# Weighted values summed by accumulating transposes, turned back afterwards, and head squares summed on the array

## The diff under test

Each 128-wide half of each block is now turned by an accumulating transpose, so the sum over h stands in PSUM with channels on the partitions (banks 6 and 7), after 32 transposes. No pair is added up beforehand on VectorE or GpSimd. VectorE copies both halves to SBUF and TensorE turns them back into bank 0; ScalarE squares both halves, and a matmul with a 128 x 8 matrix sums the squares of each head. That matrix has the value `D2**0.5 / (HD*(1-LAM_INIT)**2)` and the root's scale is now `qscale` (the square of `rstd` times `D2**-0.5`).

```diff
+C_HEAD = C_TRI + E * E
+C_ALL = C_HEAD + 8
+    c[q, C_HEAD + q // HD] = D2 ** 0.5 / (HD * (1.0 - LAM_INIT) ** 2)
...
@@ scalar
             act.wait_ge(pv_done, 1)
-            nc.scalar.activation(sq[:], ps[:, 0, 0:C].rearrange("p (h d) -> p h d", h=NH), ACT.Square,
-                                 scale=rstd[:, 1:2]).then_inc(sq_done, 1)
-            act.wait_ge(var_ready, 3)
-            nc.scalar.activation(rms[:], ssq[:], ACT.Sqrt, bias=cs[:, C_EPS:C_EPS + 1],
-                                 scale=1.0 / (HD * (1.0 - LAM_INIT) ** 2)).then_inc(root_kept, 1)
+            nc.scalar.activation(sq[:, 1, :], ps[:, 7, 0:T], ACT.Square).then_inc(sq_done, 1)
+            act.wait_ge(uT_kept, 1)
+            nc.scalar.activation(sq[:, 0, :], ps[:, 6, 0:T], ACT.Square).then_inc(sq_done, 1)
+            act.wait_ge(ssq_done, 1)
+            nc.scalar.activation(rms[:], ps[:, 4, 0:NH], ACT.Sqrt, bias=cs[:, C_EPS:C_EPS + 1],
+                                 scale=qscale[:, 0:1]).then_inc(root_kept, 1)
@@ gpsimd
-            link(weighted(14, prod[3][:, 0:BANK]))
-            nc.gpsimd.tensor_tensor(prod[3][:, 0:C], prod[3][:, 0:C], prod[3][:, C:2 * C], ALU.add).then_inc(pool_pv, 1)
+            weighted(14, prod[3][:, 0:BANK]).then_inc(pool_pv, 1)
@@ tensor
             def add_heads(sem, count, src, first=False, last=False):
                 pe.wait_ge(sem, count)
-                blocks = range(src.shape[-1] // C)
-                for h in blocks:
-                    ins = nc.tensor.matmul(ps[:, 0, 0:C], ident, src[:, h * C:(h + 1) * C],
-                                           start=first and h == 0, stop=last and h == blocks[-1])
+                for h in range(2):
+                    for c in range(KC):
+                        ins = nc.tensor.matmul(ps[:, 6 + c, 0:T], src[:, h * C + c * P:h * C + (c + 1) * P], ident,
+                                               is_transpose=True, start=first and h == 0, stop=last and h == 1)
                 return ins
 
             add_heads(pv_part, 1, prod[0][:, 0:BANK], first=True)
+            add_heads(pool_pv, 1, prod[2][:, 0:BANK])
             add_heads(pv_part, 2, prod[0][:, BANK:2 * BANK])
-            add_heads(pool_pv, 1, prod[2][:, 0:BANK])
             add_heads(pv_part, 3, prod[1][:, 0:BANK])
             add_heads(pool_pv, 2, prod[2][:, BANK:2 * BANK])
-            add_heads(pv_part, 4, prod[1][:, BANK:BANK + C], last=True).then_inc(pv_done, 1)
-            keep_clock(8, 3)
+            add_heads(pv_part, 4, prod[1][:, BANK:2 * BANK])
+            add_heads(pv_part, 5, prod[4][:, 0:BANK])
+            add_heads(pool_pv, 3, prod[3][:, 0:BANK], last=True).then_inc(pv_done, 1)
+            keep_clock(3, 3)
+            for c in range(KC):
+                pe.wait_ge(uT_kept, c + 1)
+                last = nc.tensor.transpose(ps[:, 0, c * P:(c + 1) * P], uT[:, c, :], ident)
+            last.then_inc(u_turned, 1)
+            for c in (1, 0):
+                pe.wait_ge(sq_done, 2 - c)
+                last = nc.tensor.matmul(ps[:, 4, c * 8:(c + 1) * 8], sq[:, c, :], cs[:, C_HEAD:C_ALL], start=True, stop=True)
+            last.then_inc(ssq_done, 1)
+            keep_clock(6, 3)
@@ vector
-            own = prod[1][:, 0:BANK]
-            weighted(4, ps[:, 2, :]).then_inc(vchain, 1)
-            weighted(6, own).then_inc(vchain, 1)
-            chain[0] += 2
-            dve.wait_ge(vchain, chain[0])
-            nc.vector.tensor_tensor(own, ps[:, 2, :], own, ALU.add).then_inc(pv_part, 1)
-            own = prod[1][:, BANK:BANK + C]
-            link(weighted(8, ps[:, 3, :]))
-            dve.wait_ge(pool_pv, 3)
-            link(nc.vector.tensor_tensor(own, ps[:, 3, 0:C], prod[3][:, 0:C], ALU.add))
-            nc.vector.tensor_tensor(own, ps[:, 3, C:2 * C], own, ALU.add).then_inc(pv_part, 1)
-
+            weighted(4, prod[1][:, 0:BANK]).then_inc(pv_part, 1)
+            weighted(6, prod[1][:, BANK:2 * BANK]).then_inc(pv_part, 1)
+            weighted(8, prod[4][:, 0:BANK]).then_inc(pv_part, 1)
+
+            dve.wait_ge(pv_done, 1)
+            nc.vector.tensor_copy(uT[:, 0, :], ps[:, 6, 0:T]).then_inc(uT_kept, 1)
             dve.wait_ge(sq_done, 1)
-            nc.vector.tensor_reduce(ssq[:], sq[:], AX.X, ALU.add).then_inc(var_ready, 1)
+            nc.vector.tensor_copy(uT[:, 1, :], ps[:, 7, 0:T]).then_inc(uT_kept, 1)
+            dve.wait_ge(u_turned, 1)
             dve.wait_ge(root_kept, 1)
```

More of the change, by code:

```diff
@@ L68 @@
 C_TRI = C_SEL + 64
-C_ALL = C_TRI + E * E
+C_HEAD = C_TRI + E * E
+C_ALL = C_HEAD + 8
 def constants():
@@ L163, in perceiver_layer @@
         lsum, lexp, nlam = sb("lsum", [P, 2]), sb("lexp", [P, 2]), sb("nlam", [P, 1])
-        sq, ssq, rms = sb("sq", [P, NH, HD]), sb("ssq", [P, NH]), sb("rms", [P, NH])
+        sq, uT, rms = sb("sq", [P, KC, T]), sb("uT", [P, KC, T]), sb("rms", [P, NH])
         x2 = sb("x2", [P, C])
@@ L209, in perceiver_layer @@
         root_kept = sem("root_kept")
-        sq_done = sem("square_done")
+        sq_done, uT_kept, ssq_done, u_turned = sem("square_done"), sem("uT_kept"), sem("sum_of_squares"), sem("u_turned")
         logit_done, lg_ready, lex_done = sem("logits_done"), sem("logits_ready"), sem("logits_exp")
@@ L564, in _ @@
             weighted(12, prod[2][:, BANK:2 * BANK]).then_inc(pool_pv, 1)
-            link(weighted(14, prod[3][:, 0:BANK]))
-            nc.gpsimd.tensor_tensor(prod[3][:, 0:C], prod[3][:, 0:C], prod[3][:, C:2 * C], ALU.add).then_inc(pool_pv, 1)
+            weighted(14, prod[3][:, 0:BANK]).then_inc(pool_pv, 1)
             down_lo(0)
             down_lo(1)
-            pool.wait_ge(var_ready, 4)
+            pool.wait_ge(var_ready, 3)
             root(2, msq[:, 1:2], 1.0, LN_EPS)
@@ L1179, in _ @@
             link(nc.vector.tensor_tensor(rk2[:], other, mine, ALU.is_equal))
-            link(nc.vector.tensor_tensor(rk2[:], rk2[:], cs[:, C_TRI:C_ALL].rearrange("p (i j) -> p i j", i=E), ALU.mult))
+            link(nc.vector.tensor_tensor(rk2[:], rk2[:], cs[:, C_TRI:C_HEAD].rearrange("p (i j) -> p i j", i=E), ALU.mult))
             link(nc.vector.tensor_tensor(rk[:], rk[:], rk2[:], ALU.add))
```

## The computation

```python
diff = att[:, :, :H, :H] - lam * att[:, :, H:, H:]          # per token, 16 x 16
out = jnp.einsum('bnah,bhnd->bnad', diff, v)                # sum over the 16 heads h
out = out * jax.lax.rsqrt(jnp.mean(out * out, axis=-1, keepdims=True) + EPS)
out = out * (1.0 - LAM_INIT)
out = out.reshape(b, n, DIM)
return out @ Wo.T + bo
```

## Where the time went without the edit

| | us |
|---|---|
| time, median of 3 runs | 164.87 (164.46 to 165.25) |
| time of the profiled execution | 164.72 |
| span of the profiled execution | 162.9 |
| PE busy | 156.2 (96%) |
| DVE busy | 108.7 (67%) |
| ACT busy | 88.5 (54%) |
| POOL busy | 114.7 (70%) |
| chain of waits, sum over the weighted values (L831) | 109.98 to 115.07 |
| chain of waits, from there to the turn of the output | 115.07 to 117.22 |

### Profiler output for the unedited kernel

One profiled execution on the slowest core, in us unless ns is written; L12 is line 12 of the kernel. 1 busy time (PEld: TensorE's weight loads), 2 busy tenths in 40 slices (PEclk: granted clock), 3 DMA queues, 4 the chain that ended last, 5 costly groups with the idle time before them and its releaser, 6 DMA issues.

```text
span 162.9 us, 3370 instructions
## 1 busy us (share of the span) xinstructions
PE 156.2 (96%) x1344; PEld 130.9 (80%) x1344; DVE 108.7 (67%) x187; ACT 88.5 (54%) x158; POOL 114.7 (70%) x77
## 2 busy tenths in 40 slices
PE   7999999998999999999999999979999999999993
PEld 7886899985888888888897763668898788888883
DVE  0699897867987688978324689798355844334552
ACT  3494454355676868677895165150242599433340
POOL 1036999959995029999997599979910099999800
PEclk9999999999999999999999999999999999999999
DMA  4993089999998299305129300000480983000000
GB/s 151 302 371 143 4 177 205 305 214 219 225 231 203 56 416 422 151 0 193 68 36 344 141 6 0 0 0 0 149 370 0 321 292 162 4 0 0 0 0 32
DMA packets 6451, 24.10 MB, mean 148 GB/s; under 512 B 1314, under 2 KB 1826, under 8 KB 4644
## 3 DMA queue, kind: packets, MB, share of 16 engines
q1 hardware_dynamic: 6148, 23.37, 46.9%
q10 hardware_dynamic: 288, 0.52, 1.1%
HBM read 17.47 MB, written 0.13 MB: 108 GB/s over the span
## 4 chain that ended last, share of the span: by engine, by line
PE 75%; DVE 9%; SPq 6%; DMA 6%; ACT 1%; issue 1%; POOL 0%; DVEq 0%; POOLq 0%
PE ps L639 13%; PE ps L691 11%; PE ps L705 10%; PE ps L664 7%; PE ps L895 7%; PE ps L645 6%; PE ps L586 6%; DMA kstack_a<-k_lo 6%; PE ps L811 6%; SPq L260 4%; PE ps L831 3%; PE ps L879 2%; SPq L238 2%; PE ps L631 1%; PE ps L741 1%
## 5 line engine op out<-in xcount | busy, mean ns | idle before, releaser
L1000 DVE TENSOR_REDUCE part_max<-ps 128x1 f32<-128x1024 f32 x32 | 37.9, 1219 | 9.6 <-PE ps L664 9.6
L363 ACT ACTIVATE probs<-ps 128x512 f32<-128x512 f32 x64 | 35.2, 598 | 11.8 <-PE ps L691 11.5
L514 POOL TENSOR_TENSOR gate_up_lo<-gate_up,gate_up_hi 128x1024 fp32r<-128x1024 f32 x16 | 37.9, 2389 | 1.2 <-ACT gate_up_hi L373 0.9
L519 POOL TENSOR_TENSOR down_lo<-down,down_hi 128x1024 fp32r<-128x1024 f32 x8 | 19.0, 2395 | 9.4 <-ACT down_hi L379 9.4
L705 PE MATMUL ps<-probs,vals 128*32 128x128 f32 x512 | 17.3, 276 | 0.0
L1192 DVE SCALAR_TENSOR_TENSOR th<-th,ps 128x512 f32<-128x512 f32 x8 | 5.5, 689 | 14.9 <-ACT th L429 14.9
L705 PEld LDWEIGHTS ps<-probs,vals 128*32 128x32 f32 x512 | 13.0, 110 | 2.1
L525 POOL CAST gate_up_hi<-gate_up 128x1024 fp32r<-128x1024 f32 x8 | 8.1, 1044 | 8.9 <-DMA gate_up<-in_wgu 8.9
L645 PEld LDWEIGHTS ps<-cs 128*128 128x128 f32 x96 | 11.6, 193 | 1.0 <-issue 1.0
L429 ACT ACTIVATE th<-ps,half_rstd 128x512 f32<-128x512 f32 x8 | 5.5, 687 | 12.6 <-PE ps L639 12.5
L645 PE MATMUL ps<-cs 128*128 128x128 f32 x96 | 12.0, 275 | 0.0
(11 more groups left out here) (192 smaller groups left out, 349.0 us busy)
## 6 DMA issues: line engine op xcount, KB each, us to landing
gate_up<-in_wgu SPq DMA_DIRECT2D x8, 1024.0 KB, 6.0
down<-in_wdn SPq DMA_DIRECT2D x8, 512.0 KB, 4.4
kstack_a<-k_hi SPq DMA_DIRECT2D x8, 256.0 KB, 5.0
kstack_b<-k_hi SPq DMA_DIRECT2D x8, 256.0 KB, 5.6
ctx_raw<-in_ctxT SPq DMA_DIRECT2D x3, 512.0 KB, 6.8
kstack_a<-k_lo SPq DMA_DIRECT2D x4, 256.0 KB, 7.1
kstack_b<-k_lo SPq DMA_DIRECT2D x4, 256.0 KB, 8.3
wqkv_s<-in_wqkv SPq DMA_DIRECT2D x1, 768.0 KB, 9.7
```

The source lines that it names most:

```text
L363: nc.scalar.activation(probs[g % PT][:], ps[:, score_bank(g), :], ACT.Exp).then_inc(expd, 1)
L514: nc.gpsimd.tensor_tensor(gu_lo[e][:, kc, :], gu_w[e][:, kc, :], gu_hi[e][:, kc, :].bitcast(F32), ALU.subtract).then_inc(gu_lo_done, 1)
L519: nc.gpsimd.tensor_tensor(dn_lo[e][:], dn_w[e][:], dn_hi[e][:].bitcast(F32), ALU.subtract).then_inc(dn_lo_done, 1)
L1000: nc.vector.tensor_reduce(part_max[:, a:a + 1], ps[:, 2 * (a % 2):2 * (a % 2) + 2, :], AX.XY, ALU.max).then_inc(piece_max, 1)
```

## Measured

The edit hardly moved the run time (-0.37%).

The changed kernel took 164.29 us in the median of 20 runs, the kernel before 164.94 us in 20 runs beside it: a ratio of 0.9963, with a 95% interval from 0.9950 to 0.9976. That is 0.65 us less, clear of noise, and within 0.5%. The profiled execution of the changed kernel took 164.14 us with a span of 162.2 us, against 164.72 and 162.9 us.

A forecast was written before the change was run, and what follows sets the result against it. The prediction took the stage as one dependent chain, its sum held by the adds before and by TensorE's transposes after. 1.4 us won in the sum minus 0.6 us lost behind it gives 0.8 us: 164.1 us, range 163.4 to 164.8.

The forecast's parts named there:

- What held the sum before: Sum over weighted values, 109.98 to 115.07: said to wait for VectorE and GpSimd adding pairs, not for TensorE's own work.
- Length of the new sum: Sum on TensorE: 32 transposes take 3.5 us from 109.98, plus about 0.2 us drain; ready at 113.7, 1.4 us earlier.
- The possibility named for the other side: Sum on TensorE: each accumulating f32 transpose runs as two instructions, 64 at 0.12 us; sum ends 117.9, kernel about 168.3 us.
- The longer end of the stage: From sum to turn of the output: 2.75 us instead of 2.15 us, 0.6 us lost; output at 2.64 us.
- the 0.1 us for which the filler was blamed: Behind the sum on TensorE: keep_clock(6), 12 instructions in 1.46 us, ends at 2.75 us, just behind the output at 2.64 us.
- The path after is unchanged: Rest of the kernel after this stage: the path stays the same, so the stage's net 0.8 us reaches the end.

## Looking back

### Why the prediction was right, and where it was not

**What held the sum before: wrong.** The prediction said that the sum of the weighted values waited for VectorE and GpSimd to add pairs, not for TensorE's own work. The trace of the kernel before, read again, shows TensorE nearly without a gap in it:

```profile
L831 PE MATMUL ps<-prod,cs x22: 378/380/484, 110.0 to 114.7; 128*128 128x256 f32 x22
its engine sat idle before it (us, times) until:
  DVE prod L1135: 2.5, 2
  DVE prod L1153: 0.2, 1
```

Only 0.2 us of idle time lie inside the sum (the 2.5 us stand before it). Its timeline has the last added pair, and the weight loads that waited for it:

```profile
113.88 0.42 DVE L1153 TENSOR_TENSOR prod<-ps,prod 128x256 f32<-128x256 f32 x1
114.35 0.30 PEld L831 LDWEIGHTS ps<-prod,cs 128*128 128x128 f32 x2 [0.19 <-DVE prod L1153]
```

The kernel before was balanced: 22 identity instructions at 0.2125 us make 4.7 of its 5.09 us, and the last added pair came at 114.30. With the adds taken away and identity matmuls kept, the sum took 7.19 us and the kernel 2.4 us more. The adds had been sparing TensorE 2 us; the prediction took them for mere delay. The forecast did not suffer from this, because it never used the cause: it read the old length off the trace and counted the new one from the pace of transposes. Had the change dropped the adds alone, the same reading would have promised a gain where there was a loss.

**The main cause of the gain, shown:** an accumulating f32 transpose takes TensorE 0.108 us where an instruction of a plain f32 matmul over 256 columns takes 0.2125 us, two of either to a 256-wide block of products. Sixteen blocks then cost 3.5 instead of 6.8 us, few enough for the adds to be dropped. With transposes alone, the adds put back, the sum ended 0.27 us sooner than before, and turning the sum back made the whole stage 0.29 us longer than before (8.27 us instead of 7.98 us; the time rose by 1.3 us, of which a part lies outside the profiled span and is not explained). With both the sum took 3.73 instead of 5.09 us. The Trainium skill, page "TensorE: Matmul & The Clock Gate", section "Part 4: PE-mode transpose", tells of about 275 ns for a bf16 transpose of 128 x 128 in a kernel's context. Here one of f32 lasted 273 ns in the median, so the trace agrees with that length; but most of it overlaps with its neighbours, and it is the pace of 0.108 us that counts:

```profile
L833 PE MATMUL ps<-cs,prod x32: 272/273/328, 109.9 to 113.3; 128*128 128x128 f32 x32
```

The same page, section "Terms", calls the transpose mode four times faster for FP32; in this kernel, where every instruction of either kind has a weight load of its own, a block took 0.22 us as transposes and 0.43 us as identity matmuls, a factor of 2, and the measurement decides.

**Length of the new sum: right.** 32 transposes at 0.11 us from 109.98 were to end at 113.7, set by TensorE itself; they ended at 113.60, 1.2 us after the last product, and from their start at 109.87 they took 3.73 us. The possibility named for the other side, two instructions for each transpose, did not occur: the trace has 32.

**The longer end of the stage: right in size.** The prediction had 2.75 us from the sum to the turn of the output, against 2.15 us; it was 2.71 us. The output came 2.64 us after the sum, just as forecast. The weight loads of the filler matmuls (`keep_clock`) ended 0.02 us before it, and the turn followed it by 0.06 us, as it did before; so the 0.1 us for which the filler was blamed did not arise. With the squares taken as before, on ScalarE and VectorE behind the turn back, this part took 3.06 us, 0.9 us more than before; so summing them on the array was worth 0.35 us, and the turn back is what costs.

**"The path after is unchanged": missed by 0.22 us.** The stage gave the 0.8 us that were forecast (7.98 to 7.19 us), and the kernel 0.65 us. From the turn on, the changed kernel took 43.38 us instead of 43.16 us, nearly all of it in the experts' gate and up projections: twelve instructions in 2.79 us instead of 2.75 to 2.78 us, in each of the six steps where the chain shows them, 0.20 us in sum. The kernel before with only its table of constants 32 bytes longer, as the change has it, took 2.79 us for them and 43.40 us for this part, so the turned sum is not needed for it. That run was on another chip; but one group of these instructions has there the same shortest, median and longest duration as in the other kernels with 32 bytes more (392/394/397 ns, against 387/390/398 ns with the old table), which points to the place of the tiles in memory. How the place acts is open. This is most of why the kernel gained 0.65 us where 0.8 us was forecast. The prediction gave its highest chance, 0.47, to a gain of over 0.5%, though its own 0.8 us is just under 0.5% of the time; the measured gain is 0.4%.

### What to carry to other kernels

Before an engine's inputs are blamed for the length of a sum, count its instructions times their pace and compare with the stretch: 22 x 0.2125 us filled 92% of it here, and taking work off the suppliers while the receiver stayed as slow made the kernel 2.4 us slower. A sum on TensorE whose terms are 128 x 128 and f32 can be made by accumulating transposes at half the cost of identity matmuls, but the result lies turned; whatever can use it turned (here the squares) should, and the way back (here 0.9 us) has to be counted. When two limits are balanced, a change of one alone shows nothing or a loss, so test both halves apart and together.

### What the runs showed of the hardware that was not expected

- Transposes of f32 add up in PSUM, one instruction for each 128 x 128 block, at 0.108 us.
- The granted clock of TensorE stayed at 1.00, the upper level of 2.4 GHz, during 3.5 us in which it did nothing but transposes, after 1.2 us without any matmul, as the windows of the changed kernel show (stretch; its length, busy times and counts for each engine; granted clock; share and rate of DMA):

```profile
109.90:113.40 3.50, 3.50 (x32) 3.46 (x33) 2.30 (x4) 0.00 (x0) 3.50 (x4) 1.00 0.00 0
```

- Matmuls that a change doesn't touch can still change their pace: the same twelve gate-and-up instructions took 2.74 to 2.76 us (once, in the first expert's step, 2.78 us) in the two kernels with the old table of constants, and 2.78 to 2.80 us in all six with a longer one. In the four kernels with 32 bytes more, on different chips and with both kinds of sum, one group of them has the same 392/394/397 ns as shortest, median and longest. Starts at multiples of 64 or 128 bytes did not undo it, and the mechanism is open.
